# GpSimd makes both halves of the table parts, and a batch is normalised one pass later

### What does this kernel compute?

```python
h_mod = einsum('bnme,ed->bnmd', concat([h_i, h_j]), W_pre) + b_pre
deg = adj.sum(-1); deg_safe = maximum(deg, 1.0)
mean = einsum('bnm,bnmd->bnd', adj, h_mod) / deg_safe
std = sqrt(relu(s2 / deg_safe - mean * mean) + EPS)      # s2: the same sum of h_mod squared
mx = max(where(adj > 0, h_mod, -1e9), axis=2); mn = min(where(adj > 0, h_mod, 1e9), axis=2)
m = concat([mean, mx, mn, std])
m_all = concat([m, m * log(deg + 1) / AVG, m * AVG / log(deg + 1)])
out = layernorm(x + concat([x, m_all]) @ W_post + b_post)
```

### Which lines change?

GpSimd copies each half of the upper parts (rounding to fp32r) right ahead of its own subtraction, and ScalarE's copies are gone. Square sums, root, reciprocal and multiply of a batch's norm are moved from its pass Z to the pass after it (Y), so there is one pass more. The reciprocal comes after the last but one round (r = 11) and not after the last; the root of the variance goes from slot 8 to slot 11 in ScalarE's order.

```diff
         def steps(eng, one_step):
-            for s in range(B + 3):
-                one_step(s, s % 4, "".join(n for i, n in enumerate("PQMZ") if 0 <= s - i < B))
+            for s in range(B + 4):
+                one_step(s, s % 4, "".join(n for i, n in enumerate("PQMZY") if 0 <= s - i < B))
...
@@ ScalarE @@
-            def upper_parts(b, c, k):
-
-                wait(act, s_tab, TAB * b + K + k)
-                wait(act, s_tabT_ps, TFILLS * (b - 1))
-                g = slice(GH * k, GH * (k + 1))
-                nc.scalar.activation(parts[c % 2][:, g, 0, :], table[c % 2][:, g, :], ACT.Copy) \
-                    .then_inc(s_upper, 1)
...
-                if at(s, 1):
-                    upper_parts(0, 0, 1)
...
-                    if "Q" in has and f == 0 and not at(s, 1):
-                        upper_parts(q, c - 1, 1)
...
-                    if "P" in has and f == 12:
-                        upper_parts(p, c, 0)
...
-                    if "Z" in has and f == 8:
-                        square_sums(n, c - 3)
-                    if "Q" in has and f == 8:
+                    if "Y" in has and f == 8:
+                        square_sums(o, c - 4)
+                    if "Q" in has and f == 11:
                         std_root(q, c - 1)
-                    if "Z" in has and f == 9:
-                        norm_root(n, c - 3)
+                    if "Y" in has and f == 9:
+                        norm_root(o, c - 4)
@@ VectorE @@
-                    if "Z" in has and r == FILLS - 1:
-                        norm_inverse(n, c - 3)
+                    if "Y" in has and r == FILLS - 2:
+                        norm_inverse(o, c - 4)
@@ GpSimd @@
-            def lower_parts(b, c, k):
-
-                wait(pool, s_upper, H * b + k + 1)
+            def table_parts(b, c, k):
+
+                wait(pool, s_tab, TAB * b + K + k)
                 wait(pool, s_tabT_ps, TFILLS * (b - 1))
                 g = slice(GH * k, GH * (k + 1))
+                nc.gpsimd.tensor_copy(parts[c % 2][:, g, 0, :], table[c % 2][:, g, :]).then_inc(s_upper, 1)
+                wait(pool, s_upper, H * b + k + 1)
                 nc.gpsimd.tensor_tensor(parts[c % 2][:, g, 1, :], table[c % 2][:, g, :], parts[c % 2][:, g, 0, :],
                                         ALU.subtract).then_inc(s_lower, 1)
...
                 if "Q" in has:
-                    lower_parts(s - 1, c - 1, 1)
+                    table_parts(s - 1, c - 1, 1)
...
-                if "Z" in has:
-                    normalise(s - 3, c - 3)
+                if "Y" in has:
+                    normalise(s - 4, c - 4)
                 if "P" in has:
-                    lower_parts(s, c, 0)
+                    table_parts(s, c, 0)
```

More of the change, by code:

```diff
@@ L423, in one_step @@
             def one_step(s, c, has):
-                p, q, m, n = s, s - 1, s - 2, s - 3
+                p, q, m, n, o = s, s - 1, s - 2, s - 3, s - 4
                 if at(s, 1):
```

### What did one profiled run look like?

The page is one execution under the profiler, slowest core; times in us unless marked ns, Lnnn a source line. Parts: engine busy times, 40 slices in busy tenths (PEclk is TensorE's granted clock), DMA queues, the critical chain, the costliest instruction groups (busy, mean ns, idle before and its releaser), DMA issues.

```text
span 674.6 us, 13528 instructions
## 1 busy us (share of the span) xinstructions
PE 593.7 (88%) x4419; PEld 415.6 (62%) x4419; DVE 602.7 (89%) x713; ACT 562.9 (83%) x1194; POOL 405.0 (60%) x561
## 2 busy tenths in 40 slices
PE   4799899988999999999999999999999999999874
PEld 3466566665666666666666666666666666666653
DVE  2798799987999999999999999999999999999974
ACT  4798888888988888989888889988888899888830
POOL 3487689774556776555567655555676555557611
PEclk9697799997999999999999999999999999999965
DMA  7442020000000000000000000000000000000000
GB/s 233 170 146 83 24 79 10 24 25 25 17 17 17 24 25 25 24 24 17 9 25 25 24 26 25 20 20 10 24 24 25 24 25 18 10 3 5 5 5 8
DMA packets 20120, 23.13 MB, mean 34 GB/s; under 512 B 3412, under 2 KB 11732, under 8 KB 20052
## 3 DMA queue, kind: packets, MB, share of 16 engines
q1 hardware_dynamic: 20052, 22.26, 10.2%
HBM read 20.15 MB, written 2.10 MB: 33 GB/s over the span
## 4 chain that ended last, share of the span: by engine, by line
PE 41%; ACT 36%; issue 10%; DVE 7%; ACTq 0%; POOL 0%; POOLq 0%; DVEq 0%
ACT hot L489 15%; PE ps_main L393 11%; PE ps_a L362 9%; PE ps_hot L349 7%; ACT tableT L495 6%; DVE acc L636 6%; ACT parts L523 3%; PE ps_b L418 3%; PE ps_b L414 3%; PE ps_b L415 3%; ACT acc L529 2%; ACT uv L503 2%; PE ps_a L343 2%; ACT adjT L469 2%; PE ps_b L336 2%
## 5 line engine op out<-in xcount | busy, mean ns | idle before, releaser
L636 DVE TENSOR_TENSOR acc<-ps_main,acc 128x1024 f32<-128x1024 f32 x384 | 468.9, 1221 | 46.4 <-PE ps_main L393 31.5
L489 ACT ACTIVATE hot<-ps_hot,hot_bias 128x512 fp32r<-128x512 f32 x416 | 284.9, 698 | 8.2 <-PE ps_hot L349 8.0
L393 PE MATMUL ps_main<-hot,tableT 64*128 64x256 f32 x1664 | 214.9, 338 | 15.0 <-DVE acc L636 13.5
L393 PEld LDWEIGHTS ps_main<-hot,tableT 64*128 64x128 f32 x1664 | 128.0, 191 | 101.6 <-issue 54.4
L495 ACT ACTIVATE tableT<-ps_a 128x512 fp32r<-128x512 f32 (+1 forms) x224 | 126.8, 566 | 62.1 <-PE ps_a L362 54.9
L349 PE MATMUL ps_hot<-mask,sign 128*128 128x256 bf16 x832 | 168.0, 285 | 8.0 <-ACT hot L489 5.6
L810 POOL TENSOR_TENSOR result<-y_out,rstd 128x128 f32<-128x128 f32 x32 | 26.2, 820 | 199.6 <-DVE rstd L653 199.6
L362 PE MATMUL ps_a<-ident_r,parts 128*128 128x128 f32 x832 | 111.5, 256 | 37.4 <-ACT tableT L495 23.8
L792 POOL TENSOR_TENSOR parts<-table,parts 128x832 fp32r<-128x832 f32 x64 | 129.3, 2034 | 19.0 <-ACT parts L523 18.6
L362 PEld LDWEIGHTS ps_a<-ident_r,parts 128*128 128x128 f32 x832 | 84.4, 142 | 82.5 <-issue 77.6
L626 DVE TENSOR_TENSOR table<-table,ps_b 128x52 f32<-128x52 f32 (+2 forms) x192 | 82.7, 432 | 15.8 <-PE ps_b L336 15.5
(11 more groups left out here) (85 smaller groups left out, 620.5 us busy)
## 6 DMA issues: line engine op xcount, KB each, us to landing
adj_in<-in_adj_dram SPq DMA_DIRECT2D x32, 256.0 KB, 2.5
adj_all<-in_adj_dram SPq DMA_DIRECT2D x8, 1024.0 KB, 5.3
x_in<-in_x_dram SPq DMA_DIRECT2D x32, 64.0 KB, 1.7
out_dram<-result SPq DMA_DIRECT2D x32, 64.0 KB, 1.7
sign_f<-in_sign_dram SPq DMA_DIRECT2D x1, 832.0 KB, 4.5
w_ms<-in_L_gnn_W_post_dram SPq DMA_DIRECT2D x2, 48.0 KB
w_mx<-in_L_gnn_W_post_dram SPq DMA_DIRECT2D x2, 48.0 KB
w_fold<-in_L_gnn_W_post_dram SPq DMA_DIRECT2D x2, 48.0 KB
```

What stands on the lines that cost most here:

```text
L393: last = pe.matmul(ps_main[(c + f) % 2][:, j, r % 2, :], tableT[c % 2][rows, r, :], hot[c % 2][rows, r, :], start=True, stop=True)
L489: nc.scalar.activation(hot[c % 2][:, 2 * f:2 * f + 2, :], ps_hot[(c + f) % 2][:], ACT.Relu, bias=hot_bias[:, 0:1]).then_inc(s_hot, 1)
L636: nc.vector.tensor_tensor(a, ps_main[(c + r) % 2][:], a, ALU.max).then_inc(s_acc, 1)
```

### How long did it take before?

| what | before |
|---|---|
| time, median of 3 (lowest to highest) | 675.2 us (673.47 to 675.41) |
| the profiled execution: time, span | 676.39 us, 674.6 us |
| busy, VectorE / TensorE matmul / ScalarE / GpSimd | 602.7 / 593.7 / 562.9 / 405.0 us |
| granted TensorE clock, mean; 200 to 640 us | 0.954; 1.00 |
| one pass in the middle, from one second fold's start (299.32 us) to the next (318.70 us) | 19.38 us |
| GpSimd's idle time ahead of the normalisation, waiting for the reciprocal | 199.6 us in 32 waits |

### What did the forecast say?

VectorE was taken to set the pace in the middle, idling only 0.76 us of a 19.38 us pass. 675 us, minus 10 over 30 passes, plus 2.5 for start and end, gave about 668 us, range 654 to 693.

### Faster or slower?

Faster: a run takes 1.6% less time than it did.

The changed kernel takes 663.2 us (median of 4, 662.39 to 663.29) beside 674.3 us (672.42 to 675.41) of the kernel before: a ratio of 0.9835, with a 95% interval of 0.9809 to 0.9862. It is faster by 11 us, and the profiled spans differ by 13.2 us (661.4 against 674.6 us).

The account below looks back on a forecast made before the run.

Parts of the forecast that it names:

- main cause: Head of each middle pass: TensorE's matmuls stand behind ScalarE's copies; removing these gains about 0.5 us, at most 0.76 us.
- term for VectorE's folds: Middle passes: GpSimd's copy of about 1 us runs into the first fold; folds lose about 0.4 us more than now.
- term for the start: Passes 2 to 5, where GpSimd also sums degrees, lose 2 us together.
- The step that failed: Middle passes: multiply and first copy start about 1.5 us earlier, the copy meets the first fold; folds lose 0.4 us more.
- the forecast of 0.35 us a pass: Middle passes: with a 1 us copy, a pass gets 0.35 us shorter; 30 passes give -10 us.
- The extra pass: At the end of the run: the one added pass costs about 0.5 us.
- The other side: Middle passes: a 2.4 us copy delays the first fold by 1.6 us; kernel about 700 us; slower given 0.33.

### Why was the prediction right?

The prediction was 668 us for the changed kernel; it took 663.2 us. It had the direction and, within 5 us, the size. Its main cause was the right one. Its term for VectorE's folds was wrong in sign, and its term for the start was right only by luck.

**The main cause is ScalarE's relief.** The change takes two copies of 0.9 us in each pass off ScalarE. TensorE's stretch from the first look-up of a batch to its fifth (VectorE's wait is for the sixth) then closes up: by the timelines it ran from 315.35 to 322.01 us before (6.66 us) and from 313.13 to 319.19 us after (6.06 us). That is the 0.60 us by which a pass got shorter (19.38 to 18.77 us); the rest of the pass stayed at 12.7 us. With both copies put back on ScalarE into an unread tile and everything else left as changed, the stretch was 6.66 us again (319.78 to 326.44 us), the pass 19.37 us and the time 680.1 us. The prediction named this mechanism, expected 0.5 us from it and bounded it by VectorE's wait of 0.76 us. The row that it went by shows only that VectorE waited for TensorE; that TensorE's stretch hung on ScalarE's copies is shown by putting them back.

The second fold also got 0.37 us shorter, but that gained nothing. Both folds lie inside TensorE's stretch, where VectorE has time to spare. With the copies put back the fold stayed at 1.05 us and the pass was as long as before, while VectorE's waits for look-ups grew from 7.7 to 12.4 us (between 250 and 450 us of each run). By the same account the pass would have been 18.77 us with the old fold too, since VectorE still waits 0.45 us in it; this is an estimate, and no run shows it.

**The two copies aren't worth the same.** With the head copy left on ScalarE and the late one on GpSimd, the stretch was 6.14 us and the pass 18.85 us: the removal of the late copy alone is worth about 0.53 of the 0.61 us. It let ScalarE start the accumulator 0.55 us after TensorE's first look-up (308.62 to 309.17 us) where before it was 1.05 us (315.35 to 316.40 us). With the late copy gone, the head copy costs only 0.08 us more. The prediction pointed only at the head copy. What the removal of the head copy alone is worth stays open: the run with the late copy left on ScalarE (708.5 us) changed the folds as well.

**The step that failed: the copy runs into the first fold, and the folds lose 0.4 us more.** The copy's length was judged well (nearer 1 us; it is 0.97 us). GpSimd's work also moved ahead nearly as said: the norm's multiply starts 1.08 us ahead of the first fold where it started 0.12 us behind it, 1.2 us earlier (the prediction had 1.5). But the copy ended at 314.95 us while the fold started at 314.80, and the fold took 0.70 us, as free as ever. The copy stood where otherwise the two-input subtraction would have stood; the subtraction came after the fold had started and waited for it (2.29 against 1.97 us). It now starts 1.52 us ahead of the second fold (315.03 and 316.55 us) where it started 0.83 us ahead (317.87 and 318.70 us), so less of it is left when that fold comes, and the fold takes 1.04 us where it took 1.41.

So the folds lost 0.37 us less, not 0.4 us more. Of the 0.26 us between the forecast of 0.35 us a pass and the 0.61 us measured, about 0.15 us is the part of that expected loss which the wait was not to absorb, and 0.10 us is relief that was put at 0.5 us and was 0.60. The forecast also spread its gain over 30 passes, 10 us in all. Here the last 25 passes gained 15.4 us, and the earlier ones only made good part of the loss at the start.

That the copy shields the fold is shown by both kernels whose subtraction follows the norm's multiply directly: with the deferred norm alone the first fold took 1.79 us and the time was 683.8 us; with the late copy left on ScalarE the folds took 1.79 and 1.99 us and the time was 708.5 us. The Trainium skill, page "SBUF — State Buffer", section on the sides of SBUF and their ports, states that VectorE, with two SBUF inputs, and GpSimd share a port pair under an exclusive lock held for a whole instruction. The trace agrees for the subtractions: with the deferred norm alone the first fold ends 0.55 us after the subtraction that started ahead of it (318.72 and 318.17 us), and the accumulations, with one input from PSUM, keep 1.2 us beside one. For the copy it shows no such wait: the fold that started 0.15 us before the copy's recorded end was no longer than a free one, but GpSimd's recorded times are rough, and an overlap that short decides nothing.

**The loss at the start had the right net size and the wrong cause.** The prediction gave 2 us to the degree sums of passes 2 to 5; by the seventh second fold the changed kernel was 2.1 us behind. But it had been 7.6 us behind at the first one, and the reason lies in pass 1: GpSimd's early copies and subtractions met VectorE's small operations on the weights (4.8 us for three that take 0.7), TensorE then waited 2.48 us for an accumulation, and its clock was at half from 42 to 64 us. One wait, which holds GpSimd until the weights are done, brought 655.9 us, 7.3 us less. The agreement of 2 and 2.1 us is luck. How much of the 7.3 us is the shorter operations (3.2 us earlier accumulations) and how much the clock isn't settled.

**The end.** The extra pass was given 0.5 us; from the last second fold to the end both kernels take 9.4 us, so it cost nothing there.

**The other side.** The slow outcome, about 700 us by a copy of 2.4 us that delays the first fold, did not come since the copy is short. That GpSimd can delay the first fold is real: a subtraction started ahead of it made it 1.79 us instead of 0.69. The prediction took the deferral of the norm only as a shift of GpSimd's work. It is also what makes the move of the copies pay: with the copies moved and the norm left in its old place, ScalarE waited 1.86 us for the scaled sum in a long pass, TensorE then stood still for 2.62 us, and the kernel took 722.4 us.

### What carries over to other kernels?

When an engine with idle time takes over work, look at which of its instructions will stand beside which of the saturated engine's: with one of two equal copies of 0.9 us moved, the pass was 18.85 us where it stood in front of the first subtraction, and 20.42 us where it stood behind it. An engine's relief is worth what it takes off the stretch that sets the pace, not its own length: 1.8 us of copies gave 0.60 us, and 0.53 us of that came with one of two equal copies. Time saved where an engine has slack comes back as waiting: the second fold's 0.37 us bought nothing. Look at the start of the run as closely as at the middle; a few small operations held up there, with the half clock that followed, cost 7.3 us, half of what all the middle passes gained.

### What did the runs show of the hardware?

- An operation of VectorE that reads and writes SBUF can wait for GpSimd even with one tensor input: the weights' TENSOR_SCALAR of 65x64 elements took 1.94 us beside a subtraction of 1.96 us, and 0.19 us without. The Trainium skill, page "SBUF — State Buffer", section on the sides of SBUF and their ports, counts VectorE's two-port performance modes among what takes the shared pair; whether this instruction ran in one, no row shows.
- A short wait of TensorE can cost more than itself. Waits of 2.48 us and 2.62 us were followed by a granted clock of 0.50 (1.2 GHz), in which the four matmuls of a look-up round took 0.79 us where they take 0.50; the waits of 0.35 to 0.65 us in each middle pass left the clock at 1.00, and so did one of 1.56 us in the kernel whose head copy stayed on ScalarE. The length of one wait does not settle it, though: in the kernel before, waits of 0.60 and 0.84 us came shortly after one another (ahead of 51.22 and 52.90 us), and from the second on such a round took 0.80 us too.
- GpSimd's rate depends on the operation: 832 elements took 0.88 us as an undisturbed copy to fp32r, and 512 elements 1.49 us as the comparison that makes the mask.
